# Order of the work in a step, banks of the last batch's products, and place of the pads, in a tokenizer, attention and expert kernel

## The edit

Six things change; the work itself stays the same.

1. TensorE: while there is an embedding, `turn_2` goes from its place behind `turn` into the middle of `embed`; for the last 38 tiles (t >= LAST_TURN = 90) it goes behind the products, in a bank of its own (bank 1).
2. The last batch's products (u >= LAST = 96) alternate between banks 6 and 2, and 7 and 3, and need only the product before the last one to be read.
3. ScalarE: `normalise_2` comes first in a step and is split (its second half, `finish_rows`, comes later), `keep_turned` comes before `keep_h`, `x_high` comes later, and `root_norms` moves from the end of one step into the next.
4. VectorE: `choose`, the first instruction of `place` (now `read_ranks`) and `sum_q4` come early in a step, and `x_low` late. TensorE's `queries` and `route` wait for `read_ranks` and no longer for the whole count.
5. The pads of the first 8 lists are issued before the wait for the table, those of the second 8 behind the loads of the first three blocks.
6. Only the table of the first 71 blocks is made before the blocks start; the second one is made in three parts, in slots 4, 8 and 12.

```diff
+        LAST = (B - 1) * TILES
+        LAST_TURN = LAST - 6
+        def p2_at(u):
+            return half(2 if u >= LAST and u % 2 else 6, 0)
+        def p1_at(u):
+            return half(3 if u >= LAST and u % 2 else 7, 0)
+        def turn_2_at(t):
+            return half(1 if t >= LAST_TURN else 6, 0).bitcast(F16)
+        def p_free(u):
+            return u - 1 if u >= LAST + 2 else u
...
             def load_block(n):
                 if n == 0:
-                    sp.wait_ge(waits_made, 2)
+                    store_pads(0)
+                    sp.wait_ge(blocks_made, 1)
                     tiles_landed(rows_stored, 32, ALL - RING, ALL)
-                    store_pads(0)
-                    store_pads(1)
+                    sp.wait_ge(pads_stored, 16 * (E + 1))
+                if n == SETS[1][0]:
+                    sp.wait_ge(blocks_made, 2)
                     sp.wait_ge(pads_stored, 32 * (E + 1))
...
                 if n + 2 < NBLOCKS:
                     load_block(n + 2)
+                if n == 0:
+                    store_pads(1)
...
             def queries(G):
                 if G >= 4:
-                    pe.wait_ge(before_made, G - 3)
+                    pe.wait_ge(ranks_read, G - 3)
...
             def product_2(u):
                 if u >= 1:
-                    pe.wait_ge(p2_used, u)
+                    pe.wait_ge(p2_used, p_free(u))
                 if u >= 6:
-                    pe.wait_ge(xn2T_made, u - 5)
+                    pe.wait_ge(xn2T_made, min(u - 5, LAST_TURN))
...
             def turn_2(t):
                 pe.wait_ge(xn2_lo_made, t + 1)
-                pe.wait_ge(p2_used, min(t + 6, ALL))
-                if t + 6 >= ALL and t >= 1:
-                    pe.wait_ge(xn2T_made, t)
-                o = half(6, 0).bitcast(F16)
+                if t < LAST_TURN:
+                    pe.wait_ge(p2_used, t + 6)
+                else:
+                    pe.wait_ge(k2_made, ALL)
+                    pe.wait_ge(xn2T_made, t)
+                o = turn_2_at(t)
...
             def embed(g):
                     mm = three(pe, o, hi, lo, w_tok[:, 0, k, :], w_tok[:, 1, k, :], k == 0, k == KC - 1)
+                    if k == KC // 2 - 1 and g >= LEAD + 6:
+                        turn_2(g - LEAD - 6)
                 mm.then_inc(h_made, 1)
...
# TensorE, a step
                 if s < ALL:
                     embed(s)
+                if s >= ALL and u - 6 < LAST_TURN:
+                    turn_2(u - 6)
                 if 0 <= s - 4 < ALL:
                     turn(s - 4)
-                if 0 <= u - 6 < ALL:
-                    turn_2(u - 6)
...
                     product_1(u)
                     product_2(u)
+                if LAST_TURN <= u - 6 < ALL:
+                    turn_2(u - 6)
...
# ScalarE, a step
+                if 0 <= u - 5 < ALL:
+                    normalise_2(u - 5)
                 if 0 <= s - 6 < ALL:
                     keys_high(s - 6)
                 if 0 <= s - 4 < ALL:
                     normalise(s - 4)
                 if 0 <= s - 6 < ALL:
                     fourth_keys(s - 6)
-                if 0 <= u - 5 < ALL:
-                    normalise_2(u - 5)
-                if s // 4 + 1 < ALL // 4:
-                    x_high(s // 4 + 1, s % 4)
+                if s % 4 == 0 and 0 <= u < ALL:
+                    root_norms(u // 4)
+                if 0 <= u - 6 < LAST_TURN:
+                    keep_turned(u - 6)
                 if s < ALL:
                     keep_h(s)
                 if 0 <= s - 4 < ALL:
                     xnT_high(s - 4)
-                if 0 <= u - 6 < ALL:
-                    keep_turned(u - 6)
+                if 0 <= u - 5 < ALL:
+                    finish_rows(u - 5)
+                if s // 4 + 1 < ALL // 4:
+                    x_high(s // 4 + 1, s % 4)
                 if 0 <= u + 1 < ALL:
                     q2_high(u + 1)
+                if LAST_TURN <= u - 6 < ALL:
+                    keep_turned(u - 6)
...
# VectorE, a step (add_attention first, as before)
+                if s % 4 == 0 and 0 <= u - 12 < ALL:
+                    read_ranks((u - 12) // 4)
+                if s % 4 == 2 and 0 <= u + 2 < ALL:
+                    sum_q4((u + 2) // 4)
+                if s % 4 == 3 and 0 <= u - 11 < ALL:
+                    choose((u - 11) // 4)
                 if s == LATE_COUNT + 1:
...
                     keep_counts(bank[7])
-                    table(0)
-                    table(1)
+                    block_counts(0)
+                    block_rows(0)
+                    block_masks(0)
...
-                if s // 4 + 1 < ALL // 4:
-                    x_low(s // 4 + 1, s % 4)
+                if s % 4 == 3 and s // 4 + 1 < ALL // 4:
+                    x_low(s // 4 + 1, 3)
...
                     q2_low(u + 1)
+                if s % 4 < 3 and s // 4 + 1 < ALL // 4:
+                    x_low(s // 4 + 1, s % 4)
...
-                if s % 4 == 1 and 0 <= u + 3 < ALL:
-                    sum_q4((u + 3) // 4)
-                if s % 4 == 3 and 0 <= u - 11 < ALL:
-                    choose((u - 11) // 4)
...
# VectorE, a slot of the blocks
+                if n == 4:
+                    block_counts(1)
+                if n == 8:
+                    block_rows(1)
+                if n == 12:
+                    block_masks(1)
```

More of the change, by code:

```diff
@@ L251, in build @@
             sem("sel_made"), sem("ranks_made"), sem("slots_made"), sem("before_made"))
+        ranks_read = sem("ranks_read")
         out_stored = [sem(f"out_stored{n}") for n in range(RING)]
@@ L261, in build @@
         y_stored = [sem(f"y_stored{n}") for n in range(UC)]
-        tanh_made, gates_made, waits_made = sem("tanh_made"), sem("gates_made"), sem("waits_made")
+        tanh_made, gates_made = sem("tanh_made"), sem("gates_made")
         def all_meet(eng, k):
@@ L457, in _ @@
             all_meet(pe, 1)
[L459 to L476, removed]
             def turn(t):
@@ L539, in product_2 @@
                 if u >= 1:
-                    pe.wait_ge(p2_used, u)
+                    pe.wait_ge(p2_used, p_free(u))
                 if u >= 6:
-                    pe.wait_ge(xn2T_made, u - 5)
+                    pe.wait_ge(xn2T_made, min(u - 5, LAST_TURN))
                 for c in range(DC):
-                    mm = three(pe, half(6, 0), q2_hi[:, u % 2, c, :], q2_lo[:, u % 2, c, :], m_at[:, b % 2, 0, c, :],
+                    mm = three(pe, p2_at(u), q2_hi[:, u % 2, c, :], q2_lo[:, u % 2, c, :], m_at[:, b % 2, 0, c, :],
                                m_at[:, b % 2, 1, c, :], c == 0, c == 1)
@@ L552, in product_1 @@
                 if u >= 1:
-                    pe.wait_ge(p1_used, u)
-                o = half(7, 0)
+                    pe.wait_ge(p1_used, p_free(u))
+                if u == LAST:
+                    pe.wait_ge(kx_kept, B)
+                o = p1_at(u)
                 for d in range(DC):
@@ L567, in turn_2, with embed @@
                 mm.then_inc(xn2_turned, 1)
+            def embed(g):
+                s, par = g % 4, g // 4 % 2
+                if s == 0:
+                    pe.wait_ge(x_hi_done, g + 4)
+                    pe.wait_ge(x_lo_done, g + 4)
+                if g >= 1:
+                    pe.wait_ge(h_kept, g)
+                b, k = chain_at(g)
+                if k == 7:
+                    pe.wait_ge(kxT_kept, b + 1)
+                if k == 8 or g == TILES + 8:
+                    pe.wait_ge(m_ready, b + 1)
+                o = half(0, 0)
+                for k in range(KC):
+                    at = k % 4 * XQ + (2 * s + k // 4) * V
+                    hi, lo = x_hi[:, par, at:at + P], x_lo[:, par, at:at + P]
+                    mm = three(pe, o, hi, lo, w_tok[:, 0, k, :], w_tok[:, 1, k, :], k == 0, k == KC - 1)
+                    if k == KC // 2 - 1 and g >= LEAD + 6:
+                        turn_2(g - LEAD - 6)
+                mm.then_inc(h_made, 1)
             def route(G):
@@ L573, in route @@
                 if G >= 1:
-                    pe.wait_ge(before_made, G)
+                    pe.wait_ge(ranks_read, G)
                 for t in range(4 * G, 4 * G + 4):
@@ L639, in up @@
                     pe.wait_ge(w_lo_made, 10)
-                    pe.wait_ge(k2_made, ALL)
+                    pe.wait_ge(xn2T_made, ALL)
+                    pe.wait_ge(p2_used, ALL)
+                    pe.wait_ge(p1_used, ALL)
                 pe.wait_ge(xT_made, n + 1)
@@ L828, in normalise_2, with finish_rows @@
                     act.wait_ge(xn2_lo_made, t - 1)
-                if t >= RING:
-                    act.wait_ge(rows_stored[t % RING], 32 * (t // RING))
                 settled(act)
+                act.activation(xn2_32[:, t % 2, :], h_b[:, t % RING, :], ACT.Identity, scale=rstd2[:, s:s + 1],
+                               bias=norm_by2[:, 1, s:s + 1]).then_inc(xn2_made, 1)
+            def finish_rows(t):
+                s = t % 4
```

(52 more changed lines are left out.)

## The program it belongs to

```python
h = tok(x, W)                      # patches of 16, rfft over the patch, product with W
def attn(x):                       # once for each batch
    q, k, v = split(x @ W_qkv + b_qkv)
    q, k = q - mean(q), k - mean(k)
    k2 = l2norm(k * k / (sum(k * k) + 1e-7), over tokens)
    q2 = l2norm(q * q / (sum(q * q) + 1e-7), over features)
    return (v + q2 @ (k2.T @ v) / sqrt(N)) @ W_out + b_out
h = h + attn(layernorm(h))
t = layernorm(h)
probs = softmax(t @ router_w.T); top 2 of 8, weights made to sum to 1
out = t
for e in range(8):
    out = out + combine[:, e] * (gelu(t @ w1[e] + b1[e]) @ w2[e] + b2[e])
h = h + out
```

## Baseline

| what | value |
|---|---|
| median of 3 runs | 1845.22 us |
| the profiled execution's own time | 1842.99 us |
| its span | 1840.7 us |
| TensorE busy (PE) | 1545.9 us, 84% |
| VectorE busy (DVE) | 1144.7 us, 62% |
| ScalarE busy (ACT) | 1089.6 us, 59% |
| GpSimd busy (POOL) | 808.4 us, 44% |
| granted TensorE clock, mean | 0.955 |
| PE busy, 400 to 1000 us (embedding and attention together) | 535.35 of 600 us, granted clock 0.99 |
| PE busy, 1000 to 1150 us (the embedding runs out) | 97.64 of 150 us, granted clock 0.82 |
| PE busy, 1200 to 1300 us (from the steps to the blocks) | 32.43 of 100 us, granted clock 0.67 and 0.61 |
| PE busy, 1350 to 1700 us (blocks) | 319.60 of 350 us, granted clock 1.00; POOL 290.76 us, DMA share 0.85 |

### One profiled run, no edit

The page is one execution under the profiler, slowest core; times in us unless marked ns, Lnnn a source line. Parts: engine busy times, 40 slices in busy tenths (PEclk is TensorE's granted clock), DMA queues, the critical chain, the costliest instruction groups (busy, mean ns, idle before and its releaser), DMA issues. The chain is left out here.

```text
span 1840.7 us, 45216 instructions
## 1 busy us (share of the span) xinstructions
PE 1545.9 (84%) x13769; PEld 1331.7 (72%) x13769; DVE 1144.7 (62%) x3867; ACT 1089.6 (59%) x2756; POOL 808.4 (44%) x672
## 2 busy tenths in 40 slices
PE   7999999888989889989898747741999999899995
PEld 6899888777878778877777535530887777777774
DVE  5466676676776676766676677662655555555553
ACT  1577767777767777767777556640544444444442
POOL 0011111233333333333333323451788888788887
PEclk9999999999999999999998869975999999999998
DMA  3433322333433333433322353324788888788886
GB/s 97 119 89 90 91 77 85 100 113 108 123 100 111 112 119 105 123 94 118 110 89 82 113 158 101 122 101 152 133 142 143 136 145 139 129 140 141 141 145 93
DMA packets 175271, 212.99 MB, mean 116 GB/s; under 512 B 21440, under 2 KB 148544, under 8 KB 174912
## 3 DMA queue, kind: packets, MB, share of 16 engines
q1 hardware_dynamic: 121856, 139.03, 26.5%
q0 software_dynamic: 53184, 71.08, 22.9%
HBM read 100.68 MB, written 109.35 MB: 114 GB/s over the span
## 5 line engine op out<-in xcount | busy, mean ns | idle before, releaser
L1415 POOL DMA_INDIRECT out<-y_all,row_at x284 | 452.6, 1594 | 131.6 <-issue 51.0
L1390 POOL TENSOR_TENSOR k4acc<-k4acc,k 128x256 f32<-128x256 f32 x124 | 94.6, 763 | 636.9 <-ACT k L757 636.9
L1396 POOL DMA_INDIRECT xs_rows<-xrow,slot_u x256 | 259.4, 1013 | 168.1 <-DVE slot_u L1199 92.0
L277 PE MATMUL bank<-w_tok,x_hi 128*128 128x256 f32 x1024 | 304.6, 297 | 19.9 <-DVE m_at L1133 8.6
L278 PE MATMUL bank<-w_tok,x_lo 128*128 128x256 f32 x1024 | 291.3, 285 | 0.0
L279 PE MATMUL bank<-w_tok,x_hi 128*128 128x256 f32 x1024 | 291.3, 284 | 0.0
L858 ACT ACTIVATE g_all<-bank,col 128x256 f32<-128x256 f32 x284 | 119.1, 470 | 209.1 <-PE bank L279 209.1
L277 PEld LDWEIGHTS bank<-w_tok,x_hi 128*128 128x128 f32 x1024 | 197.5, 193 | 27.7 <-issue 20.7
L278 PEld LDWEIGHTS bank<-w_tok,x_lo 128*128 128x128 f32 x1024 | 198.0, 193 | 0.6
L279 PEld LDWEIGHTS bank<-w_tok,x_hi 128*128 128x128 f32 x1024 | 197.7, 193 | 0.0
L1069 DVE TENSOR_TENSOR x_lo<-x_raw,x_hi 128x576 fp32r<-128x576 f32 x124 | 100.9, 814 | 117.9 <-ACT x_hi L764 117.5
(11 more groups left out here) (226 smaller groups left out, 4606.6 us busy)
## 6 DMA issues: line engine op xcount, KB each, us to landing
x_raw<-x_in SPq DMA_DIRECT2D x128, 288.0 KB, 3.3
xg_all<-xs_rows SPq DMA_DIRECT2D x142, 258.0 KB, 3.3
h_rows<-h_a SPq DMA_DIRECT2D x128, 128.0 KB, 1.8
h_b<-h_rows SPq DMA_DIRECT2D x128, 128.0 KB, 3.3
out<-h_b SPq DMA_DIRECT2D x128, 128.0 KB, 3.2
xs_rows<-xnT SPq DMA_DIRECT2D x18, 258.0 KB, 2.8
out<-y_all,row_at POOLq DMA_INDIRECT x284
xs_rows<-xrow,slot_u POOLq DMA_INDIRECT x256, 3.0
```

Of the source, the lines that this page charges most:

```text
L277: eng.matmul(o, hi, w_hi, start=first, stop=False, skip_group_check=free)
L1390: pool.tensor_tensor(k4acc[:, p, :], k4acc[:, p, :], k4[:, t % 2, :], ALU.add).then_inc(k4_added, 1)
L1396: pool.indirect_dma_start(xs_rows[x], bass.IndirectOffsetOnAxis(slot_u[:, t // 4 % 2, t % 4, x:x + 1], 0), xrow[:, t % RING, :].bitcast(F3 ...
L1415: pool.indirect_dma_start(out, bass.IndirectOffsetOnAxis(row_at[:, r, hh:hh + 1], 0), y[r][:, hh * D:hh * D + D], None, compute_op=ALU.add)\
```

## Forecast, written ahead of the run

Up to about 1235 us TensorE sets the order of a loop of steps, with waits for ScalarE and VectorE; the 560 us block loop stays. Gains 33 + 20 + 20 = 73 us give 1772 us, range 1740 to 1810.

## On the chip

The kernel now needs 1.2% less time.

The kernel after takes 1821.77 us (median of 4 runs, 1821.28 to 1824.39) beside 1846.32 us for the kernel before in the same comparison: ratio 0.9877, 95% interval 0.9849 to 0.9904, so 24.5 us or 1.2% less. The forecast was 1772 us, 1740 to 1810.

The account below looks back on a forecast made before the run.

Parts of the forecast that it names:

- the 73 us of the sum: Whole kernel: gains of 33 us in full steps, 20 us in the last batch, 20 us into the blocks.
- the full steps: TensorE-ordered steps before the last batch: waits of 56.5 us aimed at, 33 us counted as gain.
- the last batch: Transposes wait 48.2 us for the product's reader in their half bank; separate banks undo this, 20 us counted.
- the way into the blocks: Last scatter to first block's load: pads moved, load near 1256 us, 23 us earlier, 20 us net.
- The three waits: TensorE in full steps: 29.6 us for turned rows' copy, 13.6 for the count, 13.3 for choice of experts.
- The tie at the transposes: Last batch: transposes wait 48.2 us for the reader of the product in their half bank; new banks undo it.
- The giving back: Block loop: second set of pads and parts of the second table may cost 3 us of the 23.
- The strongest way to the other side: TensorE waits 1.2 us for the embedding's bank in each of 88 full steps: 106 us lost, 1878 us; slower 0.03.

## Looking back

### Why the prediction was wrong

The direction was right, and the size three times too large: 73 us were forecast, 24.5 us measured. **The main cause of the measured 24.5 us is the earlier first block**: with the pads and the second table moved and the steps left as they were, the kernel fell by 14.9 us (1844.5 to 1829.65 us). **The rewritten steps gave only some 7 to 10 us because, on VectorE and ScalarE, the new order made late what TensorE needs next**: with three pieces of work put elsewhere in that order, and all else as changed, the kernel took 1773.1 us, 48.7 us less.

Between the two profiled executions 21.7 us were gained, 51.3 us less than the 73 us of the sum. Of these, 25.2 us are missing in the full steps, 12.0 us up to the end of the fill, 9.2 us in the last batch and 4.9 us in the way into the blocks.

- *The full steps* (33 us of 56.5 us of removed waits forecast, 7.8 us gained). This is the step that failed: "a removed wait partly comes back at the next producer; I count 33 us" put a share on what had to be followed from engine to engine. The three waits, for the copy of the turned rows, the count and the choice of experts, went, and two new ones of 30.5 and 30.4 us took their place: the transposes, now in the middle of the embedding, waited for VectorE's read of the product, and the key sums for the low part of the keys, which VectorE makes behind the early choice of experts and the early sum of fourth powers. Behind that sum it also ran at the same time as GpSimd's sum over the keys, and took 1.03 us in place of 0.48.
- *Removing either new wait by itself gave nothing in the full steps.* With the transposes moved behind the embedding, the first fell by 20 us, the waits behind it grew by 33, and the kernel took 1835.3 us. With the low keys first on VectorE, the second wait went, but 25.5 us of idle time appeared before the keys' product, the granted clock fell behind it in most groups of four steps, and the full steps took 651.7 us, 5.1 us more than after; the whole kernel took 1814.4 us by its gain in the last batch and the fill. With the choice moved late as well, that idle time stayed (1832.6 us): VectorE stood 2.36 us for ScalarE's high part of x, which the change had made late in every step while VectorE's low part of it stayed early in every fourth. With that one high part early again, the same kernel took 1773.1 us, its full steps 622.8 us. Alone, without the two moves on VectorE, the early high part gave 15.7 us (1806.1 us), but only 6.2 us of it in the full steps. So the two ties hid each other there, and only the kernel with both undone was freed of them; both without the late choice was not run. That VectorE stands in line agrees with the Trainium skill (PSUM — Partial Sum Buffer, Engine vs sequencer instructions), which calls the queues of ScalarE and VectorE strictly first in, first out; the trace shows it in those 2.36 us, in which the work behind the low part of x does not start.
- *The fill* (no term in the forecast: it was put at nothing without a reason). The first 48 tiles took 11.1 us longer. With the split of x early in the first 40 steps, the kernel fell by 7.2 us, and the first 36 tiles took 167.3 us again, as before the change; with only the high part of every fourth step early, the first 48 tiles took 254.9 us, against 255.3 before. TensorE had no wait for x there before the change, so the late split had none to remove.
- *The last batch* (20 us forecast, 10.8 us gained). The tie at the transposes was undone: their wait of 48.2 us came down to 5.0. The banks are worth more than I thought: with the products back in one bank each, the kernel took 1856.5 us, 34.8 us more than after, and the last batch 290.0 us. But the rest of the change costs it 21 of the 32 us that they bring. Most of what was missing goes with the place of the low keys: put first on VectorE, alone or with other moves, they left the last batch at 249.1, 246.5 and 245.4 us, against 258.0 after. How they do it was not followed; from 1010 to 1060 us the granted clock was 0.90 with them first and 0.74 without.
- *The way into the blocks* (20 us forecast: 23 sooner, 3 given back; net 15.1 us). The mechanism was right: the first block came 21.9 us sooner after the last turned tile. The giving back was mis-sized: the block loop took 6.8 us longer, some 3 us of it a wait for the fourth block's load behind the second pads; the rest is not explained.
- *The strongest way to the other side* (TensorE waiting in every full step for the copy out of the embedding's bank) did not come: in the full steps after, no such wait is listed.

The forecast, 1772 us, lies beside the best variant's 1773.1 us, and nearly term by term: against the kernel before, that variant gains 31.6 us in the full steps, 23.4 in the last batch and 16.2 on the way into the blocks and in them. So gains of this size were there to be had, but from a kernel with three more moves, none of which the forecast names; that it agrees with that variant is luck.

### What to carry to other kernels

A wait that an engine shows is the meeting point of two queues. Before counting it as a gain, follow the producer's own queue in the new order through each step of the period: what now stands ahead of the next thing that the waiting engine needs, and for whom that stands. When an early reader of a value (here VectorE's low part of x) is kept early while its producer (ScalarE's high part) is moved late, everything behind the reader is late too. And undo a new order in pairs as well as singly: here single moves in the queues gave between 15.7 us of gain and 13.5 us of loss, three together 48.7 us.

### What the runs showed of the hardware

- Idle times of 1.27 us before the keys' product, in a stretch where TensorE is busy nine tenths of the time, can be followed by the lower clock. With the low part of the keys first on VectorE, TensorE ran the keys' product behind such a gap, then eight matmuls of two columns and the ranks. The granted clock was 1.00 from 618 to 620 us and 0.57 from 620 to 624, and the matmuls of the embedding then started 0.21 us apart (620.11, 620.33, 620.54), the 1.2 GHz level, where at the 2.4 GHz level they are 0.12 us apart. Four steps took 33.95 us with such a fall and 32.4 without, and the falls took more than the removed wait had given in the full steps. The gap alone does not decide it: from tile 51 on it stands in every group of four steps of that execution, and in 4 of the 15 groups away from a change of batch no fall came. The Trainium skill (TensorE: Matmul & The Clock Gate, A second HAM failure mode: psum-queue depth-cycling) tells of a kernel whose frequent short idle times make the clock swing between its two levels. These traces agree that short idle times can do it, though here they are few, two in four steps. Other waits did not: in the kernel after, the 1.43 us in the middle of the embedding, once in four steps, left the clock up, and it is 0.99 from 320 to 960 us; a wait of 2.16 us at the change of batch was followed by 0.57 (771 to 775 us) in one case and by no fall in another.
- One work of VectorE took twice as long beside one of GpSimd. In the kernel after, making the low part of the keys (128x256) took at most 0.49 us in the 85 tiles in which GpSimd's sum k4acc did not run beside it, and 0.59 to 1.04 us in the 43 in which it did; GpSimd's scatters beside it, in 21 of the 85, left it at 0.48 us. Before the change, 25 tiles met k4acc. So a new order can cost time by what it makes run side by side, too.
- Small moves on one engine's queue shifted the whole by up to 59.5 us: with the low keys first and the choice of experts late, the high part of x in every fourth step, late or early, is all that divides 1832.6 from 1773.1 us. Of the 49.3 us of this in the full steps, an estimate of 21 us is the lower clock (0.95 against 0.99 from 320 to 960 us, 0.115 against 0.111 us of TensorE's busy time for a matmul).
